# A graph network's setup: the attention product and its sum made in 25 pieces inside the one-hot loop

**Profiler page.** How to read it: one execution, slowest core, us unless ns; L and a number is a source line. 1 busy time by engine, 2 the same in 40 slices (tenths; PEclk the granted TensorE clock), 3 DMA queues, 4 the chain that set the end, 5 groups by cost and what they waited for, 6 DMA issues and landing times. The chain is left out here.

```text
span 5753.1 us, 126215 instructions
## 1 busy us (share of the span) xinstructions
PE 4416.9 (77%) x29811; PEld 3188.6 (55%) x29812; DVE 4334.6 (75%) x7296; ACT 2936.5 (51%) x6356; POOL 3203.2 (56%) x2462
## 2 busy tenths in 40 slices
PE   0248885777748888867886678888887999999994
PEld 0236663666536656645665667677776455555552
DVE  4756662555549999966664788888888899999998
ACT  1436662656513333315663067777776555555552
POOL 2048772666637777736775267777770344444442
PEclk9999996878868888878998899999999999999997
DMA  2434332444423333323333133433442222222221
GB/s 86 168 75 91 93 89 56 119 115 114 116 65 82 78 78 78 79 64 75 89 91 84 40 71 77 78 76 77 77 77 63 64 66 66 65 66 66 66 66 25
DMA packets 386172, 455.76 MB, mean 79 GB/s; under 512 B 150616, under 2 KB 318314, under 8 KB 386001
## 3 DMA queue, kind: packets, MB, share of 16 engines
q1 hardware_dynamic: 315926, 435.08, 27.1%
q0 software_dynamic: 68640, 19.90, 5.2%
q10 hardware_dynamic: 1560, 0.18, 0.0%
HBM read 400.43 MB, written 52.05 MB: 79 GB/s over the span
## 5 line engine op out<-in xcount | busy, mean ns | idle before, releaser
L639 POOL DMA_INDIRECT work<-table,work x990 | 1210.8, 1223 | 839.6 <-issue 506.1
L1670 PE MATMUL bank<-msplit,work 125*128 125x208 bf16 x8910 | 1043.8, 272 | 95.4 <-DVE wide L1011 41.6
L624 POOL DMA_INDIRECT ring<-table,stage x660 | 797.8, 1209 | 408.7 <-issue 269.8
L1670 PEld LDWEIGHTS bank<-msplit,work 125*128 125x128 bf16 x8910 | 824.8, 105 | 154.0 <-DVE wide L1011 43.4
L661 POOL DMA_INDIRECT wide<-x_table,wide x495 | 611.3, 1235 | 322.2 <-issue 136.2
L685 ACT ACTIVATE wide<-wide 125x240 f32 (+2 forms) x715 | 313.3, 447 | 819.0 <-DVE wide L1034 375.3
L1446 DVE TENSOR_TENSOR_SCAN work<-work,carry,bank 128x375 f32<-128x375 f32 x600 | 562.8, 980 | 198.2 <-issue 142.5
L681 POOL TENSOR_TENSOR work<-work 125x768 f32<-125x768 f32 x200 | 364.6, 1823 | 594.0 <-ACT work L897 594.0
L1680 PE MATMUL bank<-wide 125*128 x2700 | 405.0, 199 | 346.0 <-issue 249.9
L1011 DVE TENSOR_TENSOR wide<-bank,work 125x416 f32<-125x416 f32 (+1 forms) x825 | 443.9, 543 | 279.2 <-PE bank L1670 276.7
L1680 PEld LDWEIGHTS bank<-wide 125*128 125x128 bf16 x2700 | 261.7, 100 | 582.2 <-issue 515.6
(11 more groups left out here) (259 smaller groups left out, 8545.3 us busy)
## 6 DMA issues: line engine op xcount, KB each, us to landing
wide<-S_dram SPq DMA_DIRECT2D x240, 480.0 KB, 3.4
work<-pen_dram SPq DMA_DIRECT2D x300, 187.5 KB
work<-key_dram SPq DMA_DIRECT2D x165, 281.2 KB, 4.0
work<-in_dst_flat SPq DMA_DIRECT2D x200, 183.1 KB
work<-ef_parts SPq DMA_DIRECT2D x500, 72.5 KB
S_dram<-work SPq DMA_DIRECT2D x60, 480.0 KB, 2.5
wide<-rel_dram SPq DMA_DIRECT2D x55, 468.8 KB
ef_parts<-wide SPq DMA_DIRECT2D x330, 58.6 KB
```

Of the source, the lines that this page charges most:

```text
L624: pool.indirect_dma_start(out=ring[:, k, 0:width], out_offset=None, in_=source, in_offset=bass.IndirectOffsetOnAxis(ap=stage[:, k:k + 1].b ...
L639: pool.indirect_dma_start(out=tring[par][:, NT + k, :], out_offset=None, in_=source, in_offset=bass.IndirectOffsetOnAxis(ap=tstage[par][:, ...
L1670: ins = mm(bank[:, j % 4, c * 256:c * 256 + UW], oh[par][:, m, (2 * j + c) * P:(2 * j + c) * P + 128], parts[:, q, m, :, :].rearrange("p f ...
```

**Timings so far.**

- time, median of 3: 5750.41 us (5749.15 to 5752.19)
- the profiled execution: time, span: 5755.31 us, 5753.1 us
- busy: PE, VectorE (DVE), ScalarE (ACT), GpSimd (POOL): 4416.9, 4334.6, 2936.5, 3203.2 us
- first and last one-hot of the 60 start at: 131.9 and 301.3 us
- one one-hot block on DVE, median: 2.158 us
- GpSimd's first gather of the first pass starts at: 345.36 us
- DVE's first instruction of the first pass starts at: 347.89 us

**Computes.**

```python
z_src = h_src @ Ws.T
z_dst = h[dst] @ Ws.T
z_e = he @ Ws.T                                   # he: edge features, (E, 16)
e = jnp.concatenate([z_src, z_e, z_dst], axis=1) @ Wa.T
msg = jnp.einsum('ei,eio->eo', h_src, W_rel[rel_type]) * e
h_out = jax.ops.segment_sum(msg, dst, num_segments=n_nodes)
```

**Change tried.** GpSimd waits until the relation numbers are converted (`relf_ready`), and multiplies in 25 pieces of 33 columns; piece `it` waits until `2 * it + 2` one-hot blocks are made. The last 25 of the 29 turns of VectorE's one-hot loop (two blocks each) have the sum of one piece at their end. The one sum at the end of setup is left out, and a wait for all 25 stands in its place.

```diff
+ATT_PIECES = 25
...
             pool.wait_ge(ev("a2_ready"), 1)
-            nc.gpsimd.tensor_tensor(ef_sb, ef_sb, a_rows[:, 1:2, :].to_broadcast([P, C, F]), ALU.mult).then_inc(ev("att_product"), 1)
+            pool.wait_ge(ev("relf_ready"), 1)
+            with pool.Fori(0, ATT_PIECES) as it:
+                pool.wait_ge(c_made, it * 2 + 2)
+                some = ef_sb[:, ds(it * (C // ATT_PIECES), C // ATT_PIECES), :]
+                nc.gpsimd.tensor_tensor(some, some, a_rows[:, 1:2, :].to_broadcast([P, C // ATT_PIECES, F]), ALU.mult).then_inc(ev("att_product"), 1)
...
-            with dve.Fori(0, BLOCKS // 2 - 1) as it:
+            def next_onehots(it):
                 for slot in range(2):
                     dve.wait_ge(c_out[slot], it * 16 + 16)
                     dst_onehots(it * 2 + (slot + 2), slot)
+
+            with dve.Fori(0, BLOCKS // 2 - 1 - ATT_PIECES) as it:
+                next_onehots(it)
+            with dve.Fori(0, ATT_PIECES) as it:
+                next_onehots(it + (BLOCKS // 2 - 1 - ATT_PIECES))
+                dve.wait_ge(ev("att_product"), it + 1)
+                v.tensor_reduce(att[:, ds(it * (C // ATT_PIECES), C // ATT_PIECES)], ef_sb[:, ds(it * (C // ATT_PIECES), C // ATT_PIECES), :], X, ALU.add).then_inc(ev("att_sum"), 1)
...
             split(tab[:])
-            dve.wait_ge(ev("att_product"), 1)
-            do(v.tensor_reduce(att, ef_sb, X, ALU.add))
+            dve.wait_ge(ev("att_sum"), ATT_PIECES)
             v.memset(nt[2][:], 0.0).then_inc(ev("parts_ready"), 1)
```

More of the change, by code:

```diff
@@ L335, in build @@
                   "var", "root",
-                  "A_carry", "A_dist", "oh_dist", "A_tr", "A_trb",
+                  "A_carry", "A_dist", "att_sum", "A_tr", "A_trb",
                   "half_cleared", "B_ex", "B_dist", "B_sb"):
```

**After the run.** The kernel now needs 0.54% less time.

| | before | changed |
|---|---|---|
| time, median | 5751.3 us (4 runs, 5749.15 to 5752.33) | 5718.91 us (4 runs, 5713.31 to 5724.02) |
| ratio, 95% interval | | 0.9946 (0.9931 to 0.9961) |
| span of the profiled execution | 5753.1 us | 5721.9 us |
| first one-hot starts | 131.93 us | 104.85 us |
| first instruction after the one-hot loop | 309.18 us | 284.17 us |

The kernel is faster by 32.4 us, 0.54%. The last row already holds all of it: the third gather turn comes 31.24 us sooner, and the profiled execution is 31.2 us shorter. So no gain or loss shows behind that point. That the two figures agree so closely is partly chance: in the eight traces of this document the stretch from the third gather turn to the end lasted 5361.7 to 5383.8 us, with the same program behind it.

A forecast was written before the change was run, and what follows sets the result against it. The prediction took a serial setup as the bound: POOL's 27.96 us product beside DVE's 27.45 us conversion, then transposes and first one-hots. Terms 26.9 + 6 - 1 = 32 us gave 5718.5 us, range 5708 to 5733.

The forecast's parts named there:

- The sum of three terms: Whole kernel: 26.9 us from the earlier start, 6 us from the sum, minus 1 us in the loop, together 32 us.
- One mechanism that the text priced for the other side: One-hot loop: POOL and DVE exclude each other in the one-hots too, ending slower at about 5793 us; chance of slower 0.04.
- one part of the sum: End of setup: of the 13.90 us sum, some 6 us kept, the key row arriving behind the table's store.
- First step: Setup through one-hot loop: with the product behind the conversion, everything up to the loop's end starts about 26.9 us earlier.
- Second step: One-hot loop: pieces and sums fit DVE's waits; held-up one-hots and register work cost 0 to 6 us, 1 us likeliest.
- Third step: End of setup: 13.90 us sum leaves the path; some 6 us kept, as the table's store fills the key row's queue.
- the gather engine's idle time of 12.95 us before its third turn: First pass: POOL's idle time before its third gather turn caps the gain from removing the sum near 12.7 us.
- The step that failed: One-hot loop: product, sum and waits not hidden, 25 pairs at 3.2 us are 80 us, time about 5793 us; slower 0.04.

**Why the prediction was right, and which of its steps was not.**

The forecast was 5718.5 us and the measured time 5718.9 us. The sum of three terms held: 26.9, 6 and -1 us were forecast, and the traces show 27.1, 6.2 and -2.1. The agreement within 0.4 us is luck all the same, as four runs of the changed kernel spread from 5713.31 to 5724.02 us. One mechanism that the text priced for the other side was real and its price was wrong, and one part of the sum has the right size for a reason that was named only in part.

**The main cause.** While GpSimd's product of 27.96 us runs, some of VectorE's instructions on SBUF stand still: its conversion, and its one-hots, which compare two SBUF tensors. Before, the product stood on the path by holding a conversion of 0.58 us, which took 27.45 us. Cut into 25 pieces of 1.30 us behind the conversion, each started when a one-hot is just finished, it falls into a loop in which VectorE waits for TensorE's counting anyway. With the product alone in 25 pieces the kernel took 5722.4 us against 5745.2 us of the kernel before beside it, 23 of the 32 us. By the marks in the traces it is 25.0 of the 31.0 us by which the third gather turn moved, counted from the conversion. The rest comes from the sum, which left the end of setup for the same loop.

**First step: everything up to the end of the one-hot loop starts 26.9 us earlier, because the product comes behind the conversion.** The size held: the first one-hot started 27.1 us sooner, 26.9 of it counted from the start of the conversion. But the prediction gave the credit to the order, and the order alone is worth almost nothing. With the whole product moved behind the conversion, the first pair of one-hots took 29.31 us in place of 4.21, the loop ended 2.4 us sooner and the kernel took 5746.8 us against 5748.7 us. It is the cutting, in the new place, that earns the 26.9 us; pieces in the old place were not tried. The Trainium skill, on the page "SBUF — State Buffer", section "Who interferes with whom", says that a VectorE instruction with two SBUF inputs contends with a GpSimd instruction that reads SBUF. It calls the contention for the port pair that the two engines share "an exclusive lock". The trace of that run agrees: two one-hots of two SBUF inputs took 29.31 us beside a 27.98 us product, and ended 4.08 us after it.

**Second step: pieces and sums cost the loop 0 to 6 us, 1 us likeliest.** It was 2.1 us by the two traces (179.32 us against 177.25), 1.9 us against the changed kernel with neither product nor sum. That is within the range, and little more than the 1.8 us by which loops with no held one-hot differ among each other. A piece took 1.30 us and not 1.12, a partial sum 0.70 and not 0.56. As the prediction allowed, a piece holds up the next one-hot, by 0.5 us on average. Sum and hold-up are 1.2 us for every two blocks, and VectorE had waited 1.5 us.

**Third step: of the sum's 13.90 us some 6 us are kept, as the table's store still fills the DMA queue when the first key row is asked for.** The size held. The end of setup came 38.98 us sooner, 14.0 us more than the 25.0 us of the loop's end, and the first source one-hots 31.19 us sooner, so 6.2 us were kept. But the table's store is the smaller part of what held the key row. With three stores of rows of ones, 618 KB, moved far ahead of the table's store, and that store left in its place, the next load's issue fell from 8.03 us to 1.90 us and the third gather turn came 6.6 us sooner still: 12.4 of the 13.9 us were kept. Nor did the gather engine's idle time of 12.95 us before its third turn act as a limit. In that run 6.66 us of it were left, as the first gather had moved forward too.

**The step that failed: the price of the way to end slower, by which GpSimd and VectorE exclude each other in the one-hots too, 25 pairs cost 3.2 us each and the time is 5793 us.** One-hots do stand still beside the product, and the time was 5718.9 us. The price added the full piece, the full sum and the waits of each pair. The runs show that a stop of VectorE costs only what the loop cannot take up. 25 pieces of 1.30 us made the one-hots 12.0 us longer in all and the loop 1.7 us longer than one without a product. 5 pieces of 5.74 us made the one-hots 24.9 us longer and the loop 21.0 us, and the single piece of 27.98 us 25.1 and 24.3 us. The sums are not held at all: beside a piece they took the 0.70 us that they took without one, and with the sum alone in pieces the loop was no longer than before (175.64 us against 177.25).

**What the time cannot settle.** Runs of one kernel spread by 3 to 19 us here. The differences among the changed kernel (5718.9 us), the one with the rows of ones stored early (5713.4 us) and the one without product and sum (5716.9 us) are read from marks in one trace each and not from their times.

**What to carry to other kernels.**

When an instruction takes many times what its shape costs elsewhere in the trace, look for a long GpSimd instruction beside it; moving that instruction whole can merely pick another victim, as the 29.31 us pair of one-hots shows. Cut it to pieces, put them in a loop whose pace another engine sets, and start each piece at the event at which VectorE begins to wait. Keep a piece and what else is added to a turn within what VectorE waits in that turn (1.5 us for two blocks here), and price a longer piece nearly in full. Price an earlier end of a stage by everything that its next DMA then finds ahead of it in the queue.

**What the runs showed of the hardware.**

- A product on GpSimd does not slow VectorE in proportion. It stops some of its instructions whole, for as long as the product has still to run: a conversion of 0.6 us inside SBUF for 27.45 us, and, with the product moved, a one-hot of two SBUF inputs for as much (27.24 us in place of 2.16), while a cast from PSUM beside that same product kept its 0.68 us. A partial sum with one SBUF input took 0.69 to 0.70 us, beside a piece or without one. GpSimd was not held: its pieces took 1.29 to 1.30 us, with sums beside them or without.
- The same product costs 2.12 ns an element in one instruction of 13200 (27.96 us) and 2.46 ns in pieces of 528 (1.297 us).
- A DMA's issue on the sync queue can itself take long: 8.0 to 8.2 us in the three kernels where it followed the table's store by about 3.5 us (the changed kernel, the one with the sum alone in pieces, and the one with neither), 0.37 us where it followed it by 17.5 us, and 1.90 us with 618 KB less ahead, where it followed it by 4.5 us.
